# Ten weight pieces of the hypernetwork dealt out differently over the second batch's run

**Trace summary.** The page is one execution under the profiler, slowest core; times in us unless marked ns, Lnnn a source line. Parts: engine busy times, 40 slices in busy tenths (PEclk is TensorE's granted clock), DMA queues, the critical chain, the costliest instruction groups (busy, mean ns, idle before and its releaser), DMA issues.

```text
span 1015.1 us, 20749 instructions
## 1 busy us (share of the span) xinstructions
PE 955.3 (94%) x6530; PEld 782.1 (77%) x6530; DVE 740.2 (73%) x1718; ACT 568.2 (56%) x1169; POOL 231.2 (23%) x303
## 2 busy tenths in 40 slices
PE   6676899999999999999999999999999999998995
PEld 4344568888897979788887979787888879796873
DVE  3844258787878788787878878887878788886645
ACT  2354465656556574756666564746566565746442
POOL 1422601122121312121121312221221213121320
PEclk9779999999999999999999999999999999999997
DMA  8788723040403122130404021130404040210000
GB/s 273 252 284 307 253 105 94 2 147 3 144 3 115 31 69 77 40 106 1 146 1 136 11 95 51 52 94 16 131 1 146 1 126 20 79 57 2 22 22 10
DMA packets 76271, 89.42 MB, mean 88 GB/s; under 512 B 16512, under 2 KB 62864, under 8 KB 73616
## 3 DMA queue, kind: packets, MB, share of 16 engines
q1 hardware_dynamic: 70160, 63.07, 20.4%
q0 software_dynamic: 2304, 16.78, 4.6%
q10 hardware_dynamic: 3776, 9.18, 2.4%
HBM read 63.14 MB, written 25.31 MB: 87 GB/s over the span
## 4 chain that ended last, share of the span: by engine, by line
PE 85%; DMA 5%; DVE 4%; issue 3%; ACT 2%; POOL 0%; ACTq 0%; SPq 0%; DVEq 0%; POOLq 0%
PE bank L706 17%; PE bank L770 16%; PE bank L720 8%; PE bank L665 7%; PE bank L675 6%; PE bank L647 6%; PE bank L620 5%; PE bank L683 3%; DMA hyper<-w_hyper 3%; PE bank L629 3%; PE bank L787 3%; PE bank L599 2%; PE bank L807 2%; PE bank L780 1%; PE bank L692 1%
## 5 line engine op out<-in xcount | busy, mean ns | idle before, releaser
L525 POOL TENSOR_TENSOR act_lo<-act_f,act_hi 128x256 fp32r<-128x256 f32 x120 | 88.4, 737 | 368.5 <-ACT act_hi L1127 368.5
L1391 DVE TENSOR_REDUCE neg_max<-bank 128x2 f32<-128x512 f32 x256 | 162.0, 682 | 0.1
L1084 ACT ACTIVATE probs<-bank 128x512 f32<-128x512 f32 x256 | 134.6, 601 | 27.2 <-PE bank L665 15.9
L1163 ACT ACTIVATE gelu_g<-bank,r 128x256 f32<-128x256 f32 x128 | 60.8, 475 | 93.4 <-PE bank L770 92.0
L706 PE MATMUL bank<-h_hi,gh_hi 128*128 128x256 f32 x512 | 103.7, 284 | 2.8 <-DVE h_lo L1454 2.8
L1460 DVE TENSOR_TENSOR act_f<-bank,silu_g 128x256 f32<-128x256 f32 x128 | 53.7, 419 | 70.9 <-ACT silu_g L1121 70.9
L1121 ACT ACTIVATE silu_g<-bank 128x256 f32<-128x256 f32 x128 | 49.2, 385 | 99.4 <-PE bank L706 98.9
L706 PE MATMUL bank<-h_lo,gh_hi 128*128 128x256 f32 x512 | 103.5, 284 | 0.0
L706 PE MATMUL bank<-h_hi,gh_lo 128*128 128x256 f32 x512 | 103.0, 283 | 0.0
L1127 ACT ACTIVATE act_hi<-act_f 128x256 fp32r<-128x256 f32 x128 | 53.4, 417 | 75.5 <-DVE act_f L1460 72.4
L706 PEld LDWEIGHTS bank<-h_hi,gh_hi 128*128 128x128 f32 x512 | 82.7, 189 | 13.4 <-issue 9.5
(11 more groups left out here) (203 smaller groups left out, 2008.3 us busy)
## 6 DMA issues: line engine op xcount, KB each, us to landing
hyper<-w_hyper POOLq DMA_DIRECT2D x16, 1024.0 KB, 7.0
q_stack<-q_dram SPq DMA_DIRECT2D x96, 128.0 KB
k_stack<-k_dram SPq DMA_DIRECT2D x96, 128.0 KB
q_dram<-probs SPq DMA_DIRECT2D x16, 512.0 KB, 2.8
k_dram<-probs SPq DMA_DIRECT2D x16, 512.0 KB, 2.8
x_res<-xT SPq DMA_DIRECT2D x16, 256.0 KB, 2.8
delta_dram<-hyper_s ACTq DMA_DIRECT2D x15, 256.0 KB, 2.9
out<-xc SPq DMA_DIRECT2D x15, 256.0 KB, 2.5
```

Of the source, the lines that this page charges most:

```text
L525: pool.tensor_tensor(act_lo[:, c % 3, :], act_f[:, c % 2, :], act_hi[:, c % 3, :].bitcast(F32), ALU.subtract).then_inc(g_lo.sem, 1)
L1084: act.activation(probs[:, h % SLOTS], halves(SCORE_BANKS[h]), ACT.Exp, scale=float(H / D) ** 0.5).then_inc(s_exp.sem, 1)
L1163: act.activation(gelu_g[:, n % 2, :], halves(7 - n % 2)[:, 1, :], ACT.Gelu, scale=r3[:, t:t + 1])\
L1391: dve.tensor_reduce(neg_max[:, qt, :, pair:pair + 1].rearrange("p a o -> p (a o)"), halves(n % 3), AX_X, ALU.max, negate=True).then_inc(ma ...
```

**Old kernel.**

| | us |
|---|---|
| measured, median of 3 (range) | 1012.98 (1011.98 to 1014.54) |
| the profiled execution's own time | 1016.88 |
| its span in the trace | 1015.1 |
| TensorE (PE) busy | 955.3 (94%) |
| VectorE (DVE) busy | 740.2 (73%) |
| ScalarE (ACT) busy | 568.2 (56%) |
| GpSimd (POOL) busy | 231.2 (23%) |

**Reference program.**

```python
x = x + a_alpha * attention(ada_rmsnorm(x, t, ...), W_q, W_k, W_v, W_o)   # 16 heads of 16
x = x + f_alpha * (silu(h @ gate_w.T) * (h @ hidden_w.T) @ out_w.T + out_b)
x = x + down_ternary(act_quant(val * gelu(gate)))                        # u = h @ up_w.T
# the adapter: h_lang is (16, 64), Wdd and Wdu are (128*256, 64)
dWd = ((h_lang @ Wdd.T + bdd) * 0.1).reshape(B, 128, 256)
dWu = ((h_lang @ Wdu.T + bdu) * 0.1).reshape(B, 256, 128)
x = x + einsum(relu(einsum(x, Wd + dWd) + bd), Wu + dWu) + bu
out = layernorm(x) * weight + bias + tanh(cond @ lin_w.T + lin_b) ...
```

**Change tried.**

`BESIDE` names the chunk steps that carry a product: pieces 6 to 12 at steps 0, 2, 3, 5, 6, 8 and 9 instead of pieces 6 to 14 at steps 0 to 7 and 9. Pieces 13 and 14 follow the third and fourth `attend`, and piece 15 the projection of the next batch's q and k. Loads 8 to 12 stand at chunk steps 0, 2, 3, 5 and 6. Loads 13 to 15 stand behind the whole of `low_part(4)` and the wait for the row of maxima. The copies out move accordingly.

```diff
+        BESIDE = (0, 2, 3, 5, 6, 8, 9)
 # GpSimd
-                            if starts(f) and c < 7:
-                                hyper_load(8 + c)
+                            if starts(f) and c in BESIDE:
+                                hyper_load(8 + BESIDE.index(c))
                             if starts(f) and 3 <= c <= 6:
                                 low_part(3, (c - 3,))
-                            if starts(f) and c >= 5:
-                                low_part(4, (c - 5,))
                     if starts(f):
-                        low_part(4, (3,))
+                        low_part(4)
                         pool.wait_ge(max_dma.sem, max_dma.at(a))
-                        hyper_load(15)
+                        for n in range(13, NHY):
+                            hyper_load(n)
 # TensorE
-                        if starts(f) and c != FC:
-                            hyper_product(EARLY + min(c, FC))
+                        if starts(f) and c in BESIDE:
+                            hyper_product(EARLY + BESIDE.index(c))
...
-                        if starts(f) and t == 3:
-                            hyper_product(15)
+                        if starts(f) and t >= 2:
+                            hyper_product(11 + t)
...
                         project_qk(nxt, (1,))
+                    if starts(f):
+                        hyper_product(15)
                     if a:
...
                         project(a)
 # ScalarE
-                        if starts(f) and c < FC:
-                            hyper_out_piece(EARLY + c)
+                        if starts(f) and c in BESIDE and c < FC:
+                            hyper_out_piece(EARLY + BESIDE.index(c))
                     act.preload_act_table_set("natural_log_exp_and_others")
                     if nxt and f:
                         guess_a(nxt)
+                    if starts(f):
+                        hyper_out_piece(11)
+                        hyper_out_piece(12)
...
                                 exps(a, h)
-                            if starts(f) and h == 4:
-                                hyper_out_piece(14)
                     if starts(f):
-                        hyper_out_piece(15)
+                        hyper_out_piece(13)
                     if f:
                         square_g(f)
...
                         den_guess(a, 1)
+                    if starts(f):
+                        hyper_out_piece(14)
                     if nxt and f:
                         split_qk(nxt)
+                    if starts(f):
+                        hyper_out_piece(15)
```

**Outcome.** Run time stayed within half a per cent, down by 0.47%.

The changed kernel took 1009.07 us (median of 6, 1007.54 to 1011.21) against 1013.47 us (1011.98 to 1014.54) of the kernel before, on the same chip. The ratio is 0.9953 [0.994, 0.9965]: faster by 4.4 us. On a second chip the ratio was 0.9931 [0.9905, 0.9956], 1009.79 against 1016.07 us. The forecast was 8.5 us. The profiled execution of the changed kernel has a span of 1009.4 us.

A forecast was written before the change was run, and what follows sets the result against it. The prediction took the two-slot ring of hyper loads, 4.97 us a step, as the limit ahead of the scores. 9.9 us gained less 1.4 us lost gave 8.5 us, so 1012.98 - 8.5 = 1004.5 us, likely 1001 to 1009.5.

The forecast's parts named there:

- The forecast of 9.9 us ahead of the scores: Second batch's run, ahead of the scores: two ring steps fewer, 2 x 4.97 us, bring the scores 9.9 us earlier.
- a ring of two buffers that sets every step at an average of 4.97 us a piece: Ten products: each load needs the product two pieces back; eight steps took 39.75 us, 4.97 us each; six would remain.
- The allowance of 1.4 us for what comes back in the attention part: Attention part and ahead of the output projection: waits take most of the moved products' 2.1 us; 1.4 us lost, later landings.
- The mechanism named first, a shorter ring: Ahead of the scores: seven pieces, six steps of the load ring instead of eight, bring the scores 9.9 us earlier.
- That the waits at the end would take up the moved products: Attention part, ahead of the output projection: ScalarE's 2.05 us and TensorE's 1.04 us waits take most of the 2.1 us.
- That the time behind the projection keeps the gain: Behind the projection: TensorE is full there, so the predicted 8.5 us gain should last.
- The case for slower: Last three loads land serially at 11.9 us, holding TensorE, then gelu; about 1017 us; slower by over 0.3%: 0.04.

**Why the direction was right and the gain smaller than forecast.**

**The main cause of the gain.** The change took products out of a stretch in which every matmul pushes the scores back, and put them where TensorE waited for ScalarE and VectorE. With all the later hyper loads left out, so that no product could wait for one, the new layout still beat the old by 7.4 us (1001.76 against 1009.13 us on one chip) and by 4.0 us in the traced stretch from the first of the ten products to the output projection (46.06 against 50.10 us). Ahead of the scores 3.9 us went: two products of 1.06 us, the 1.33 us wait in the last chunk for act_lo, the low part of an activation that GpSimd makes (the act_hi that it needs no longer stands behind a copy of a piece on ScalarE), and half a microsecond more. The attention part took the two products and grew by nothing: its waits of 1.2 us for the exponentials and 1.0 us for o_norm, the normalised attention output, had covered them. The measured gain with the loads was 4.4 us on one chip and 6.3 us on another, where 8.5 us had been forecast.

**The forecast of 9.9 us ahead of the scores was wrong; the traces show 7.1 us.** It took the loads as a ring of two buffers that sets every step at an average of 4.97 us a piece, with six steps left of eight. In the changed kernel the ring was the limit in the last two steps alone. The first four steps took 21.32 us with no wait for a load, and 21.42 us with the loads left out: the time there was TensorE's own work, as four steps now stretch over six chunk steps. The forecast had held one chunk against one step of the ring, and had not counted the chunks that now carry no piece. The last two steps took 10.99 us, against 6.56 us without the loads: 1.06 us of product, 2.3 us until the next load was issued behind ScalarE's copy, act_hi and act_lo, and 7.57 us of landing. That is no longer than two steps of the kernel before could be (8.5 to 11.5 us); the stall of the ring now stood in one place, 4.03 us in front of the last product before the scores. Together that is 32.3 us for six steps, 5.4 us a step.

Part of the shortfall was chance. In this trace TensorE had its clock halved from before the first product, which took 1.94 us against 1.06 us in the kernel before. In a second trace of the changed kernel, with that product at full clock, the first four steps took 19.98 us, and the part ahead of the scores was 8.2 us shorter than before the change (33.08 against 41.30 us).

**The allowance of 1.4 us for what comes back in the attention part was too small in one trace of two; it was 2.5 us.** The wait for the last load was 1.38 us, about what had been allowed. The rest was the clock: after 4.03 us of waiting TensorE had 0.50 of its clock for the whole of the next 6 us, and the first attend took 1.94 us instead of 1.07. Without the loads the same part took 17.08 us instead of 20.05. The forecast had named a lower clock only in its case for a slower kernel. So the sum came to 7.1 - 2.5 = 4.6 us in place of 9.9 - 1.4 = 8.5. In the second trace the last load was waited for 0.61 us, the clock came back sooner, and the part took 18.19 us, 0.7 us more than the 17.53 us before the change; in that trace the whole stretch was 58.83 - 51.27 = 7.6 us shorter than before the change.

**The mechanism named first, a shorter ring, carried less than the moved work.** What the loads cost the stretch was 58.83 - 50.10 = 8.7 us before the change and 54.23 - 46.06 = 8.2 us after it; in a second trace of the changed kernel it was 5.2 us. The times show no saving on the loads at all: the change was worth 7.4 us without them and 4.4 and 6.3 us with them. The test that shows what was left: with the loads 8 to 12 issued ahead of act_lo, and nothing else altered, the last product before the scores waited 0.65 us, the stretch took 46.92 us, and the kernel 1004.09 us (ratio 0.9867 [0.9836, 0.9898] to the kernel before, where the change alone had 0.9953 and 0.9931).

**That the waits at the end would take up the moved products was right.** The output projection came without a wait for o_norm, and ScalarE's denominators no longer waited for a product. That the time behind the projection keeps the gain was right as well; this part took 867 to 870 us in all traces.

**The case for slower did not come.** It had the last three loads land in series at 11.9 us each and hold TensorE. They landed in time but for 1.38 us: the four parts of GpSimd's own work that stand ahead of load 13 (low_part), 4.94 us, ended at 119.4, and the product of that load stood only at 132.2.

**Open.** Load 12 landed in 7.57 us in the changed kernel and in 5.84 us with the early issue; no run settles why. With seven pieces at consecutive steps the kernel took 1011.39 us against 1009.79 us, within what the runs scatter, but its traced stretch was 56.11 us against 54.23 and 51.27 us; how much the even spacing gains stays open.

**What to carry to other kernels.**

Before a stall is put down to a ring of loads, leave the loads out in both layouts: what is still different between them is packing, and the rest is what the loads cost. In a two-buffer ring, ask what stands in the queue between the product that frees a buffer and the instruction that issues the next load; here, on top of the new layout, moving the issue ahead of one small operation took 4.4 to 7.3 us off the stretch (51.27 or 54.23 to 46.92), about as much as the layout itself (4.6 to 7.6). Before a ring's average step is carried over to another spacing, add up the other work that now lies between two of its pieces: where that is longer, as in the first four steps here, the ring is not the limit. Spreading work so that the stalls gather in one place is no gain in itself: here the 4.03 us stall was followed by a halved clock.

**What the runs showed of the hardware.**

With a single wait of 4.03 us TensorE was busy 2.73 of 7 us, and 6 us at a granted clock of 0.50 followed. In another trace of the same kernel a wait of 4.27 us cost less: the first attend was back at 1.07 us. Behind a wait of 2.84 us a product took 1.94 us, and waits of 2.33, 2.21 and 1.39 us were followed by products of 1.06 to 1.07 us. The length of the last wait does not decide it alone: products of 1.93 to 1.94 us also stood behind waits of 0.72, 0.91, 1.07 and 1.26 us, each in a stretch with other waits or at half clock just before.

The shortest landing of a 1 MB load was 4.9 us, and the median of the kernels with all loads was 6.2 to 7.2 us. The Trainium skill, "DMA: Bandwidth & Descriptors", section "Anatomy of one DMA — SWDGE (gpsimd) path", fits 2.0 us plus the bytes at 436 GB/s, which would be an estimate of 4.4 us for 1 MB. The traces are above it in every case, with other transfers under way beside the loads.
